# B rows by DMA from DRAM, decays in PSUM, and products with C shared by VectorE and GpSimd in a selective scan

## What was changed

B's rows are taken out of the projection's PSUM by ScalarE, written to DRAM, and read back by two DMAs for each pair, each one row broadcast to 64 partitions, into one of three slots; TensorE no longer spreads B, and ScalarE no longer copies it. Both decay buffers lie in PSUM (`P_m`, `P_b`), but the last decay of a layer, which stays in SBUF. States and products share a ring of six tiles: the product with C is written over the state. VectorE multiplies both units of a pair in one operation of 2 x 1024; of every fourth pair (1, 5, ..., 29) GpSimd makes the two products instead, from a copy of C that ScalarE makes. TensorE folds such a pair behind the pair after it. The weights of the second layer are loaded at the start and prepared in the first layer.

```diff
+RING = 6
+POOL_PAIRS = tuple(range(1, PAIRS, 4))
+def fold_order():
+    order = []
+    for j in range(PAIRS):
+        if j not in POOL_PAIRS:
+            order.append(j)
+        if j - 1 in POOL_PAIRS:
+            order.append(j - 1)
+    return order
+def folded_units(pair):
+    t, j = divmod(pair, PAIRS)
+    return t * UNITS + 2 * FOLD_ORDER.index(j) + 2
...
+        b_slots = spare[:, 0, :], spare[:, 1, :], fourth[:, 3, :]
+        c_copy = fourth[:, 0, :]
-        states = state[:, 0, :], state[:, 1, :], fourth[:, 0, :]
-        decays = P_m[:], fourth[:, 3, :]
+        ring = [prod4[:, i, :] for i in range(4)] + [state[:, i, :] for i in range(2)]
+        ring_pairs = prod4[:, 0:2, :], prod4[:, 2:4, :], state
+        decays, last_decay = (P_m[:], P_b[:]), fourth[:, 3, :]
...
+                def load_b(j):
+                    pair, (kk, m) = t * PAIRS + j, divmod(j, MS)
+                    row = NS * (kk % 2) + m
+                    if m == 0 and kk % 2 == 0:
+                        sp.wait_ge(b_written.sem, b_written.at(t, 16 * (kk // 2 + 1)))
+                    if pair >= 3:
+                        sp.wait_ge(*driven(2 * pair - 5))
+                    for q, rows in enumerate((lower, upper)):
+                        state_row = b_store[t, kk // 2, row + q * MS, :]
+                        sp.dma_start(b_slots[pair % 3][rows], state_row.unsqueeze(0).broadcast_to([DH, L])).then_inc(
+                            b_slot_in[pair % 3].sem, 16)
...
+                store_b(0)
+                spread_steps(0)
+                load_b(0)
+                spread_du(0)
+                spread_upper(0)
...
-                        pool.wait_ge(b_out.sem, pair + 1)
+                        pool.wait_ge(*b_in(pair))
...
                             nc.gpsimd.tensor_tensor(drives_of[n % 4], (du_high if dh else du_low)[:, kk % 2, :],
-                                                    b_all[:, pair % 2, :], ALU.mult).then_inc(drive_out.sem, 1)
+                                                    b_slots[pair % 3], ALU.mult).then_inc(drive_out.sem, 1)
+                        if pair % PAIRS - 2 in POOL_PAIRS:
+                            times_c_pool(pair - 2)
+
+                def times_c_pool(pair):
+                    pool.wait_ge(c_copied.sem, by_pool(pair))
+                    pool.wait_ge(scanned.sem, 2 * pair + 2)
+                    for n in (2 * pair, 2 * pair + 1):
+                        last = nc.gpsimd.tensor_tensor(ring[n % RING], ring[n % RING], c_copy, ALU.mult)
+                    last.then_inc(pool_multiplied.sem, 1)
...
                 def scan(back, n):
                     dve.wait_ge(exp_out.sem, n + 1)
                     dve.wait_ge(*driven(n))
-                    if n >= 3:
-                        dve.wait_ge(multiplied.sem, n - 2)
+                    if n >= RING:
+                        dve.wait_ge(summed.sem, folded_units((n - RING) // 2))
...
-                def times_c(n):
-                    dve.wait_ge(scanned.sem, n + 1)
-                    dve.wait_ge(c_mm.sem, n // 2 + 1)
-                    if n >= 4:
-                        dve.wait_ge(summed.sem, n - 3)
-                    nc.vector.tensor_tensor(prod4[:, n % 4, :], states[n % 3], P_c[:],
-                                            ALU.mult).then_inc(multiplied.sem, 1)
+                def times_c(pair, part=slice(None)):
+                    dve.wait_ge(scanned.sem, 2 * pair + 2)
+                    dve.wait_ge(c_mm.sem, pair + 1)
+                    both = ring_pairs[pair % (RING // 2)][:, :, part]
+                    return nc.vector.tensor_tensor(both, both, P_c[:, part].unsqueeze(1).broadcast_to(both.shape), ALU.mult)
...
                     scan(slice(None, None, -1) if ORDER[kk] >= 2 else slice(None), n)
-                    if n > first:
-                        times_c(n - 1)
+                    if n > first and i % 2 == 0 and (n - 1 - first) // 2 not in POOL_PAIRS:
+                        times_c(n // 2 - 1).then_inc(multiplied.sem, 1)
...
+                for pair in range(first, end - 1):
+                    j = pair - first
+                    spread_c(pair + 1)
+                    if j == 2 * MS:
                         pe.wait_ge(y_out.sem, y_out.at(t, 1))
+                    if j not in POOL_PAIRS:
+                        pe.wait_ge(multiplied.sem, by_vector(pair))
+                        add_up(pair, 0)
+                        add_up(pair, 1)
+                    if j in SKIP_PAIRS:
+                        add_skipped(SKIP_PAIRS.index(j))
+                    elif j + 1 != 2 * MS and pair + 2 < end:
+                        hold_pace()
+                    if j - 1 in POOL_PAIRS:
+                        pe.wait_ge(pool_multiplied.sem, by_pool(pair - 1))
+                        add_up(pair - 1, 0)
+                        add_up(pair - 1, 1)
```

More of the change, by code:

```diff
@@ L49, with by_vector, by_pool @@
 BLOCKS = (1, 3, 2, 0)
+RING = 6
+POOL_PAIRS = tuple(range(1, PAIRS, 4))
+def by_vector(pair):
+    t, j = divmod(pair, PAIRS)
+    return t * (PAIRS - len(POOL_PAIRS)) + j + 1 - sum(1 for k in POOL_PAIRS if k <= j)
+def by_pool(pair):
+    t, j = divmod(pair, PAIRS)
+    return t * len(POOL_PAIRS) + sum(1 for k in POOL_PAIRS if k <= j)
+def fold_order():
[6 more added lines that the diff above has]
+    return order
+FOLD_ORDER = fold_order()
+def folded_units(pair):
+    t, j = divmod(pair, PAIRS)
+    return t * UNITS + 2 * FOLD_ORDER.index(j) + 2
 def columns(spec):
@@ L110, in flag @@
             return Flag(ctx.enter_context(nc.semaphore(name)), per)
-        EW = sb("entry_weights", [128, ENTRY_COLS])
+        EW = [sb(f"entry_weights_{i}", [128, ENTRY_COLS]) for i in range(LAYERS)]
         LW = [sb(f"layer_weights_{i}", [128, LAYER_COLS]) for i in range(LAYERS)]
@@ L117, in program @@
         pick_bc = sb("pick_bc", [128, 2 * MS, 128], F32R)
+        b_rows = sb("b_rows", [128, L])
+        b_store = nc.dram_tensor("b_store", (LAYERS, 2, 2 * NS, L), F32, kind="Internal").ap()
         def lw(layer, name, a=0, n=None):
             at, rows, cols, row0 = (ENTRY if name in ENTRY else LAYER)[name]
-            table = EW if name in ENTRY else LW[layer]
+            table = (EW if name in ENTRY else LW)[layer]
             return table[row0:row0 + rows, at + a:at + (cols if n is None else a + n)]
@@ L230, in take_prepared @@
             copy(join_w[:, t, :], P[:, HALF + 128:HALF + 256])
-            return copy(W_dt[:].rearrange("p a b -> p (a b)"), P[:, 0:KD * DI])
+            return copy(W_dt[:, t, :], P[:, 0:KD * DI])
         def pair_keys(k, s):
@@ L248, in program @@
         x_in, early_in, pick_arrived = (flag(n, 16) for n in ("x_in", "early_in", "pick_arrived"))
-        layer_in, late_in = flag("layer_in", 32), flag("late_in", 32)
-        zero_clear, pad_clear, frame_clear, w_clear = map(flag, ("zero_clear", "pad_clear", "frame_clear", "w_clear"))
+        layer_in, late_in = [flag(f"layer_in_{t}", 32) for t in range(LAYERS)], flag("late_in", 32)
+        cleared = flag("cleared", 5)
+        ZEROS, PADDED, FRAME, ONES, WEIGHTS = range(1, 6)
         rate_exp, rate_out, last_half = map(flag, ("rate_exp", "rate_out", "last_half"))
@@ L270, in program @@
         du_dve, du_pool = flag("du_dve", KD // 2), flag("du_pool", KD // 2)
-        b_mm, c_mm, b_out = (flag(n, PAIRS) for n in ("b_mm", "c_mm", "b_out"))
+        c_mm, b_slot_in = flag("c_mm", PAIRS), [flag(f"b_slot_in_{i}") for i in range(3)]
+        c_copied, pool_multiplied = flag("c_copied", len(POOL_PAIRS)), flag("pool_multiplied", len(POOL_PAIRS))
         exp_out, scanned, multiplied, summed = (flag(n, UNITS) for n in (
@@ L277, in program, with b_in @@
         first_drive, drive_out = flag("first_drive", 2), flag("drive_out", UNITS - 2)
+        def b_in(pair):
+            return b_slot_in[pair % 3].sem, 32 * (pair // 3 + 1)
         def driven(n):
@@ L302, in program @@
         n_lat, n_last = (Norm(turn, eighths) for turn in (4, 5))
-        taken, fold_mm, folded, scaled, w1_one, w1_two, x_one, x_two = (flag(n) for n in (
-            "taken", "fold_mm", "folded", "scaled", "w1_one", "w1_two", "x_one", "x_two"))
+        taken, fold_mm, folded, x_one, x_two = (flag(n) for n in ("taken", "fold_mm", "folded", "x_one", "x_two"))
+        weights_ready = flag("weights_ready", 5)
+        SPAN_ONE, SPAN_TWO, SCALED, W1_ONE, W1_TWO = range(1, 6)
         gn_neg, gn_out, gn_mean, gn_sq, gn_var, gn_rs, hid_mm, hid_out = (
@@ L362, in _, with store_b, spread_steps @@
             for t in range(LAYERS):
-                for kk in range(KD):
+                def store_b(c):
+                    sp.wait_ge(b_copied.sem, b_copied.at(t, c + 1))
+                    rows = slice(64 + 32 * c, 96 + 32 * c)
+                    sp.dma_start(b_store[t, c], b_rows[rows]).then_inc(b_written.sem, 16)
+                def load_b(j):
[9 more added lines that the diff above has]
+                            b_slot_in[pair % 3].sem, 16)
```

(156 more changed lines are left out.)

93 lines of the change are left out of this document (49 added, 44 removed).

## What the kernel has to compute

```python
u_t = jnp.moveaxis(u, -1, 0)
d_t = jnp.moveaxis(delta, -1, 0)
B_t = jnp.moveaxis(Bm, -1, 0)
C_t = jnp.moveaxis(Cm, -1, 0)

def step(h, inp):
    ut, dt, bt, ct = inp
    dA = jnp.exp(dt[..., None] * A)
    h = dA * h + dt[..., None] * bt[:, :, None, :] * ut[..., None]
    y = jnp.sum(h * ct[:, :, None, :], axis=-1)
    return (h, y)
```

## Where the time went without the edit

| what | value |
|---|---|
| time, median of 3 | 793.34 us (793.33 to 810.67) |
| profiled execution, its own time | 795.5 us |
| its span on the slowest core | 793.5 us |
| mean granted clock of that core | 0.897 |
| busy: TensorE, VectorE, ScalarE, GpSimd | 598.4, 638.2, 416.1, 434.1 us |
| mean scan, by its sources: `P_m`,`spare` | 2276 ns, 22 times |
| `fourth`,`nrm` | 2396 ns, 22 times |
| `fourth`,`spare` into `state` | 2433 ns, 21 times |
| `fourth`,`spare` into `fourth` | 2699 ns, 11 times |
| a drive on GpSimd, into `fourth`, `spare`, `nrm` | 2416, 3097, 3668 ns |
| DMA of 256 KB inside SBUF, issue to landing | 2.9 to 4.4 us |

### Its profile

One profiled execution on the slowest core, in us unless ns is written; L12 is line 12 of the kernel. 1 busy time (PEld: TensorE's weight loads), 2 busy tenths in 40 slices (PEclk: granted clock), 3 DMA queues, 4 the chain that ended last, 5 costly groups with the idle time before them and its releaser, 6 DMA issues. The chain is left out here.

```text
span 793.5 us, 6498 instructions; the slowest of 8 cores (788.3 to 793.5 us)
## 1 busy us (share of the span) xinstructions
PE 598.4 (75%) x2311; PEld 254.0 (32%) x2311; DVE 638.2 (80%) x619; ACT 416.1 (52%) x451; POOL 434.1 (55%) x163
## 2 busy tenths in 40 slices
PE   5886657666586898666855765677898989889897
PEld 2342112112122333321211221222467854323454
DVE  0689999999999757999999999996345264598745
ACT  3657444454454266665434445442125564599952
POOL 0237999869999411779997699993104210000000
PEclk9787999789979699789799899998697989999999
DMA  9341210211000003031021020000000000000000
GB/s 270 104 118 27 53 26 1 53 26 39 15 0 1 0 0 80 0 76 31 0 53 26 1 53 0 1 0 0 1 0 1 1 2 0 1 1 1 1 1 7
DMA packets 5215, 21.29 MB, mean 27 GB/s; under 512 B 928, under 2 KB 1312, under 8 KB 4928
## 3 DMA queue, kind: packets, MB, share of 16 engines
q1 hardware_dynamic: 5184, 20.89, 10.4%
HBM read 8.17 MB, written 0.13 MB: 10 GB/s over the span
## 5 line engine op out<-in xcount | busy, mean ns | idle before, releaser
L1159 PE MATMUL P_y<-prod,shared_weights 128*64 128x512 f32 x544 | 172.1, 724 | 74.1 <-DVE prod L873 74.0
L426 POOL TENSOR_TENSOR spare<-soft,spare 128x1024 f32<-128x1024 f32 x60 | 184.6, 3097 | 22.9 <-ACT spare L573 22.9
L583 ACT ACTIVATE P_m<-lqhk,A_neg 128x1024 f32<-128x1024 f32 x64 | 71.6, 1119 | 110.2 <-DVE state L863 71.9
L426 POOL TENSOR_TENSOR nrm<-soft,spare 128x1024 f32<-128x1024 f32 x32 | 117.4, 3668 | 0.0
L1159 PE MATMUL P_c<-parts,pick_bc 64*128 64x512 f32 x128 | 51.3, 483 | 73.3 <-DVE prod L873 68.7
L426 POOL TENSOR_TENSOR fourth<-soft,spare 128x1024 f32<-128x1024 f32 x32 | 77.3, 2416 | 50.0 <-ACT spare L573 47.8
L573 ACT COPY spare<-P_b 128x1024 f32<-128x1024 f32 x64 | 64.7, 1011 | 73.9 <-PE P_b L1159 68.1
L873 DVE TENSOR_TENSOR prod<-state,P_c 128x1024 f32<-128x1024 f32 x84 | 99.9, 1189 | 0.1
L583 ACT ACTIVATE fourth<-delta,A_neg 128x1024 f32<-128x1024 f32 x64 | 73.5, 1149 | 28.1 <-DVE state L863 15.1
L1159 PEld LDWEIGHTS P_y<-prod,shared_weights 128*64 128x64 f32 x544 | 31.5, 152 | 168.6 <-DVE prod L873 131.1
L1159 PEld LDWEIGHTS P_c<-parts,pick_bc 64*128 64x128 f32 x128 | 20.9, 204 | 133.0 <-DVE prod L873 127.8
(11 more groups left out here) (328 smaller groups left out, 1051.3 us busy)
## 6 DMA issues: line engine op xcount, KB each, us to landing
soft<-soft SPq DMA_DIRECT2D x24, 256.0 KB, 2.9
lqhk<-delta SPq DMA_DIRECT2D x16, 256.0 KB, 3.7
shared_weights<-in_shared_w SPq DMA_DIRECT2D x1, 3892.0 KB, 22.8
delta<-delta SPq DMA_DIRECT2D x8, 256.0 KB, 4.4
entry_weights<-in_entry_w SPq DMA_DIRECT2D x2, 961.0 KB, 5.7
delta<-in_pick_w SPq DMA_DIRECT2D x1, 1024.0 KB, 11.7
pick<-in_select_w SPq DMA_DIRECT2D x1, 384.0 KB, 13.4
shared_weights<-in_shared_w SPq DMA_DIRECT2D x1, 289.0 KB, 3.7
```

The lines of the kernel that those rows point to most:

```text
L426: nc.gpsimd.tensor_tensor(drives_of[n % 4], (du_high if dh else du_low)[:, kk % 2, :], b_all[:, pair % 2, :], ALU.mult).then_inc(drive_out ...
L583: nc.scalar.activation(decays[dh], step_high[:, kk, :] if dh else step_low[:, kk % 2, :], ACT.Exp, scale=A_neg[:, t, at:at + 1]).then_inc( ...
L1159: return nc.tensor.matmul(out[:, part], lhsT, rhs[:, part], start=start, stop=stop)
```

## Forecast, written ahead of the run

VectorE was taken to bound the scan stage. The terms -38, -12, +43, +15 and +4 us were summed to about +12 us, so 803 us, range 782 to 832, with no change by 2% likeliest.

## Timing with the edit

Change in run time: +6.7%.

The changed kernel takes 847.9 us (846.9 to 848.1) against 794.5 us before: the ratio is 1.0675, 95% interval 1.0651 to 1.0700, so it is slower by 6.75%. The profiled execution's slowest core spans 846.3 us, before 793.5 us.

What follows compares the result with a forecast made beforehand.

Steps and rivals of the forecast that it cites:

- The mechanism that it named: Scan stage: the scan three pairs after a GpSimd pair waits for TensorE's late fold; VectorE idles about 3 us, 14 times.
- The savings: Scan stage: fewer products on VectorE were to save 38 us over 16 groups, and shorter scans about 12 us more.
- 12 were forecast for the scans: Scans with decays in PSUM: 2.27 us instead of 2.40 to 2.70, returning about 12 us.
- 38 were forecast: A quarter of the products leaves VectorE: four pairs take 24.1 us instead of 26.5, or 38 us over 16 groups.
- the wait's size: VectorE's wait for the late fold: a chain of some 5.3 us against one 2.2 us scan, 43 us in all.
- 15 us were added: TensorE's chain: it doubles at the slower clock, about a fifth of the time by the mean of 0.90.
- the way to end slower: TensorE, without B's matmuls, gets 1.2 GHz for most of the loop; wait over 8 us, time about 850 us; slower: 0.37.
- the forecast's other terms: Terms besides the wait: -38 us for products, -12 us for scans, +15 us for the clock, +4 us for B.
- The longer way of B: Each layer's start: B through DRAM adds about 3 us, by two DMA landings instead of a copy; summed as +4 us.

## Afterwards

### Why the prediction was wrong

The forecast was 803 us, no change by 2% the likeliest; it came out at 847.9 us against 794.5, slower by 6.75%. The mechanism that it named was the one that acts; the wait was sized too small. Its sum has two slips besides: +12 us on the 793.3 us before are 805, not 803, and about 3 us at each of two layers' starts are 6, not the 4 that were added.

**Main cause.** The scan three pairs behind a GpSimd pair writes over that pair's tiles, so it waits until TensorE has folded them. TensorE's queue holds that fold (the matmuls that add the pair's products up in PSUM) behind the spread of a further pair's C rows over the partitions, the fold of the next pair and a pacing matmul of zeros, and this chain cannot start before VectorE's double product of the next pair ends; VectorE has one scan, 2.2 us, to cover it. Fourteen scans wait 86.1 us in all. With only the order of these folds turned round, the waits were 3.1 us and the time 764.0 us, 83.9 us less and 0.9618 of before.

**The savings were right within a tenth in their sum.** Eight scans and three double products for four pairs in 24.1 us, and scans and drives that no longer meet over SBUF, were to save 50 us. Without the waits the loops over the two layers' scans are 46.0 us shorter, 403.6 us; with the order of the folds turned round they measured 406.6 us, with 3.1 us of such waits left. The parts of the forecast partly made up for each other: with all products on VectorE again the loops took 431.7 us, 17.9 us less than before where 12 were forecast for the scans, and giving pairs to GpSimd took off another 28.1 us where 38 were forecast. The groups of scans on the page average 2268 to 2282 ns, where those with both sources in SBUF averaged 2396 to 2699 before, and the drives 2351 to 2356 where they took 2416 to 3668. The Trainium skill says on the page "SBUF — State Buffer", section "Who interferes with whom", that a VectorE instruction with at most one SBUF input outside the two-port modes does not contend with GpSimd. The trace agrees: with decays in PSUM the scan has one such input, and the means are 2.27 to 2.28 us beside drives of 2.35 us.

**The step that failed: the wait's size, through the clock.** The chain was put at 5.3 us at full clock, less 2.2 us of scan, "about 3 us, 14 times: 43 us", and 15 us were added since a mean clock of 0.90 puts a fifth of the time at the lower level. Together 58 us; 86.1 us were measured. The chain took 8.12 us in the mean, at granted clocks of 0.60 to 0.69. The mean was used as if the slow stretches fell at random. They do not: the pair that goes to GpSimd takes a double product out of VectorE's sequence, TensorE's next task hangs on the product after it, and so TensorE stands idle right ahead of the chain, for 5.5 to 7.7 us in 12 of the 14 places and 2.6 us in two. In one place with 5.8 us the granted clock was 1.00 in the 4 us of work before, 0.72 in the idle stretch and 0.50 (1.2 GHz) in the first 4.4 us of the chain. With that gap filled by matmuls of zeros, the clock was 1.00 through the chain in 12 of the 14 places, the chain there took 5.2 to 5.5 us, all waits together were 54.0 us, and the kernel took 815.4 us. Six of its waits were 3.20 us; the others were longer since the filling held the chain up in four places, left a clock of 0.75 in two, and the chain had a longer link in two. Fourteen waits of 3.20 us would be 44.8 us, near the 43 us forecast for the order alone; the clock's share was the other 41 us, not 15. The Trainium skill describes the pattern on the page "TensorE: Matmul & The Clock Gate", section "HAM oscillation — how this bites in real kernels": a wait in every turn of a loop (there for a DMA) drops the clock, so that each turn's work starts cold. The trace agrees, with the 0.50 just told.

The forecast did give a TensorE at 1.2 GHz as the way to end slower, at about 850 us, which is near the time measured; but it took that to need the low clock for most of the loop and waits of over 8 us. The waits were 6.15 us, and over the loops the mean clock was 0.76 and 0.77 (between 94 and 295 us and between 380 and 592 us), where it was 0.89 and 0.93 before (between 94 and 273 us and between 362 and 541 us): a mix with a little under half of the time at the lower level. Fourteen waits of over 8 us would be over 112 us, which with the forecast's other terms makes more than 859 us; that its 850 us lies near is in part luck.

**A smaller miss: outside the loops.** The longer way of B was to cost about 4 us; the stages outside the loops take 12.6 us more (3.2 ahead of the first layer, 7.4 between the layers, 2.0 behind). Ahead of each layer's first drive VectorE waits for a transfer of delta u, 11.9 us in two, where it waited 2.2 us for ScalarE before; and behind each layer's last product it waits 15.1 us for TensorE's last folds, in two, where it was 10.5 us. The two lines of before:

```profile
DVE ysum L899 <- PE P_y L1159: 10.5, 2, 6.1
DVE spare L851 <- ACT spare L573: 2.2, 2, 1.3
```

The timeline of the first layer in the changed kernel:

```profile
41.78 1.57 SPq L428 DMA_DIRECT2D spare<-b_store  x2
...
43.39 1.23 SPq L447 DMA_DIRECT2D soft<-soft  x2
...
50.31 1.23 DVE L960 TENSOR_TENSOR spare<-soft,spare 128x1024 f32<-128x1024 f32 x1 [5.62 <-DMA soft<-soft]
```

In the one queue the copy of delta u is issued behind the loads of B, which wait for B's store; and such a copy lands 4.8 us after its issue in the median, before 2.9 us. That these cost the time is read from the trace and was not tried alone.

**The account.** Loops without waits -46.0, waits +86.1, outside +12.6: +52.7 us, and the spans differ by 52.8. The forecast had -50, +58 and +4. Of the 41 us between the two sums 28 are the waits.

### What to carry to other kernels

Where work is moved to another engine, look for the consumer whose queue takes the result in order: a result that is ready early is worth nothing behind an entry that waits for something later, and turning two entries round was worth 83.9 us here. Price a TensorE chain that others wait for at the clock that it gets after the idle stretch ahead of it, not at the mean over the stage. When an offload opens a gap on TensorE, either put work there or take the chain behind it off the path: the first brought the kernel to 815.4 us, the second to 764.0 us. The filling has to end with the wait that it fills: where it ran past it, it held the chain up by up to 2.42 us.

### What the runs showed of the hardware

- A TensorE idle for 5.8 us between bursts ran the next 4.4 us at a granted clock of 0.50. With six matmuls of zeros in such gaps the chain behind had 1.00 in 12 of 14 places; in the other two, with 2.20 and 1.76 us of idle time left between the filling and the chain, it had 0.75.
- GpSimd multiplied 128x1024 in fp32 in 2343 ns within SBUF, written over one of its inputs, while VectorE scanned from PSUM; VectorE's double product of 128x2048 with C broadcast from PSUM took 2.26 us, against two of 1.19 us apart.
